# The second edge stage of a graph network: the product with Wo moved behind the next group's product and transposes, and a column of ones added to the edge moments

## What was changed

The product with Wo (`outp`) moves in TensorE's loop from right behind the transposes (`turn`) to behind `product` and `sums`. The tile `ye` gets one more column, set to 1.0 once, and the edge moments and the column sums come from one product per tile, with 97 columns, in place of two with 96 and 1. The scatter takes the first 224 columns. TensorE waits once for the column to be set.

```diff
@@ scatter
-                                        rows[b][:, j, :], None, bounds_check=top,
+                                        rows[b][:, j, 0:YW], None, bounds_check=top,
@@ second edge stage
-            ye = tb("ye", [P, TG, YW])
+            ye = tb("ye", [P, TG, YW + 1])
@@ gram
                         for j in range(TG):
-                            pe.matmul(psT[0:DE, at:at + DE], em[b][:, j, :], ye[b][:, j, D:YW],
-                                      start=(j == 0), stop=(j == TG - 1))
-                        for j in range(TG):
-                            last = pe.matmul(psT[0:DE, at + DE:at + DE + 1], em[b][:, j, :], ones[:, :],
+                            last = pe.matmul(psT[0:DE, at:at + DE + 1], em[b][:, j, :], ye[b][:, j, D:YW + 1],
                                              start=(j == 0), stop=(j == TG - 1))
@@ TensorE's body
                         staged(GROUPS, turn, t, -2)
-                        staged(GROUPS, outp, t, -2)
                         product(*t)
                         staged(GROUPS, sums, t, 1)
+                        staged(GROUPS, outp, t, -2)
                         staged(GROUPS, gram, t, -1)
                         edges(*t)
                         staged(GROUPS, lambda *m: look_up(pe, *m), t, LEAD)
                     sums(*unit(0))
+                    pe.wait_ge(primed, 1)
                     pipeline(pe, GROUPS, body, peel=2)
@@ VectorE, before its loop
                     dve.memset(e_gram[:, :], 0.0)
+                    for b in range(NB):
+                        dve.memset(ye[b][:, :, YW:YW + 1], 1.0)
                     dve.memset(eT[NB - 1][:, GE - 1:GE], 0.0).then_inc(primed, 1)
```

## What the kernel has to compute

```
x_t = scatter_mean(x1[src] @ W2 + b2, dst)            # second layer, for rows that are a destination
x2  = relu(layer_norm(x1 + x_t, g2, be2))
y   = x2 @ Wo + bo                                     # the product with Wo
e_aggr = segment_sum(edge_attr, dst) / max(cnt, 1)     # 96 columns
h = concat([x, e_aggr, u]) @ V1 + c1 ; batch norm over all rows
# batch norm needs the moments of e_aggr: its Gram matrix and its column sums
```

## Baseline

| what | value |
|---|---|
| time, median of 3 runs | 1687.3 us (1683.73 to 1694.85) |
| profiled execution: own time, span | 1676.21 us, 1674.1 us |
| TensorE busy over the span | 1395.7 us (83%) |
| VectorE, ScalarE, GpSimd busy | 1266.5 (76%), 1114.2 (67%), 704.2 us (42%) |
| mean granted TensorE clock | 0.929 |
| products with Wo, first and last start | 366.0 us, 864.1 us |
| gathers in both edge stages, mean of one | 958 ns and 997 ns |

### Its profile

How to read it: one execution, slowest core, us unless ns; L and a number is a source line. 1 busy time by engine, 2 the same in 40 slices (tenths; PEclk the granted TensorE clock), 3 DMA queues, 4 the chain that set the end, 5 groups by cost and what they waited for, 6 DMA issues and landing times. The chain is left out here.

```text
span 1674.1 us, 37733 instructions
## 1 busy us (share of the span) xinstructions
PE 1395.7 (83%) x9169; PEld 1230.2 (73%) x9169; DVE 1266.5 (76%) x4825; ACT 1114.2 (67%) x3112; POOL 704.2 (42%) x687
## 2 busy tenths in 40 slices
PE   1788887668888788888846888869999999999998
PEld 0555565457766676677745766759999999999998
DVE  4677776546567756757738999939999999999997
ACT  0344443646666756757637999917888888888887
POOL 2777776067677767767750000002222222222221
PEclk9999999997889958969967999969999999999999
DMA  2788888254444434434319999734444444444441
GB/s 63 251 286 306 300 300 287 63 142 127 123 130 131 131 102 128 135 119 130 109 51 380 345 348 348 263 128 172 175 177 177 176 176 176 176 176 176 176 177 60
DMA packets 185176, 309.58 MB, mean 185 GB/s; under 512 B 48236, under 2 KB 116708, under 8 KB 182162
## 3 DMA queue, kind: packets, MB, share of 16 engines
q1 hardware_dynamic: 150508, 239.02, 41.8%
q0 software_dynamic: 21952, 43.39, 8.7%
q10 hardware_dynamic: 12666, 26.61, 4.1%
HBM read 207.79 MB, written 106.16 MB: 188 GB/s over the span
## 5 line engine op out<-in xcount | busy, mean ns | idle before, releaser
L1492 POOL TENSOR_TENSOR hb_d<-F_d,c_bc 128x640 f32<-128x640 f32 (+1 forms) x79 | 121.4, 1537 | 664.4 <-DVE F_d L1606 664.4
L507 POOL DMA_INDIRECT xg_b<-x_by_slot,idx_b x196 | 187.7, 958 | 134.1 <-ACT idx_b L499 67.4
L507 POOL DMA_INDIRECT xg_a<-in_x,idx_a x196 | 195.5, 997 | 72.5 <-issue 56.1
L519 POOL DMA_INDIRECT y_e_by_node<-ye_b,pidx_b x196 | 195.5, 997 | 65.9 <-issue 63.8
L1552 ACT ACTIVATE aH_d<-psH_d,bn_shift,bn_scale 128x320 f32<-128x320 f32 x314 | 182.4, 614 | 60.9 <-ACT o_d L1575 36.8
L1336 PE MATMUL psG<-H_c 128*128 128x225 f32 (+1 forms) x782 | 171.2, 366 | 57.3 <-ACT H_c L1307 57.3
L1336 PEld LDWEIGHTS psG<-H_c 128*128 128x128 f32 (+1 forms) x782 | 143.9, 192 | 84.6 <-ACT H_c L1307 55.2
L1534 PE MATMUL psO_d<-v,aH_d 128*128 128x128 f32 x1564 | 193.7, 279 | 1.1 <-ACT aH_d L1552 1.1
L1534 PEld LDWEIGHTS psO_d<-v,aH_d 128*128 128x128 f32 x1564 | 189.0, 191 | 1.6 <-issue 1.2
L1575 ACT ACTIVATE o_d<-v_d,nmr_d,r_d 128x128 f32<-128x128 f32 x391 | 159.3, 482 | 40.9 <-DVE nmr_d L1648 40.9
L1307 ACT ACTIVATE H_c<-H_c,h_s,h_r 128x128 f32<-128x128 f32 x391 | 158.5, 481 | 0.0
(11 more groups left out here) (221 smaller groups left out, 3879.3 us busy)
## 6 DMA issues: line engine op xcount, KB each, us to landing
y_e_by_node<-fill_ye SPq DMA_DIRECT2D x23, 1904.0 KB
F_c<-y_e_by_node SPq DMA_DIRECT2D x78, 560.0 KB, 4.9
F_d<-y_e_by_node SPq DMA_DIRECT2D x78, 560.0 KB, 4.0
xb_c<-in_x SPq DMA_DIRECT2D x78, 320.0 KB, 3.7
xb_d<-in_x SPq DMA_DIRECT2D x78, 320.0 KB, 2.8
out<-o_d ACTq DMA_DIRECT2D x78, 320.0 KB, 2.2
x_by_slot<-x_a SPq DMA_DIRECT2D x49, 256.0 KB, 5.6
x1r_b<-x_by_slot SPq DMA_DIRECT2D x49, 256.0 KB
```

The lines of the kernel that those rows point to most:

```text
L507: pool.indirect_dma_start(rows[b][:, j, :], None, table, bass.IndirectOffsetOnAxis(ap=idx[b][:, j:j + 1], axis=0)).then_inc(gat[b], 16)
L519: pool.indirect_dma_start(table, bass.IndirectOffsetOnAxis(ap=idx[b][:, j:j + 1], axis=0), rows[b][:, j, :], None, bounds_check=top, oob_i ...
L1492: pool.tensor_tensor(hb[b][0:pr, 0:rr, :], F[b][0:pr, 0:rr, 0:D], bc(c2_bc[0:pr, :], pr, rr), ALU.add).then_inc(hb_done, 1)
```

## Measured

New time over old: 1.042, so slower.

The change makes the kernel slower: 1758.7 us median against 1685.5 us, a ratio of 1.042 with an interval of 1.038 to 1.047. The forecast was 1679 us. The profiled execution took 1755.88 us (span 1753.8 us). All of the loss arises in the second edge stage: from the first scatter to the last it took 495.5 us before (375.9 to 871.4 us) and takes 578.1 us after (375.5 to 953.6 us), 82.6 us more. What follows the stage takes 800.2 us, and 802.7 us before.

A forecast was written before the change was run, and what follows sets the result against it. GpSimd's indirect issues were taken as the stage's main bound, TensorE's loop where its clock is low. Gains of 10 us and 1 to 2 us, partly eaten by a new ring, gave 1687 - 8 = 1679 us, range 1665 to 1692.

The forecast's parts named there:

- GpSimd sets the best pace of the stage, eight indirect issues in 10.3 us per group: Edge stage: four gathers and four scatters per 512 edges, each 0.996 us plus about 0.3 us issue, take at least 10.3 us.
- The most that could be gained: Where GpSimd starved: late indices, some 10 us hidden in the gathers' issue and 6.5 us before the last scatters, 36 us at most.
- The products with ones and the wait for x2T leave TensorE: TensorE's loop: sheds 22.3 us of products and 43.4 us of waiting over 27 groups, worth something only where GpSimd starved.
- A new ring of roughly 9 us at full clock by my estimate, 12 at half, so it eats part of the gain in the slow stretches: The later product with Wo delays VectorE's addition of bo, ahead of reciprocal, normalization and next transposes; eats part of the gain.
- gains of 11 to 12 us: A third of the first 30 us of GpSimd's starving, 10 us, plus 1 to 2 us ahead of the last scatters.
- The strongest way to the other side: The ring outlasts GpSimd's 10.3 us by 0.7 us in all 49 groups: 1721 us; slower by over 1% had chance 0.06.
- fast and slow stretches: Edge stage: at TensorE clock 0.92 GpSimd makes 40 issues in 50 us; at 0.72 only 32, with TensorE's loop the limit.

## Review

### Why the prediction was wrong

**The measured cause.** Moving the product with Wo behind the product with W2 and the next group's transposes closes a ring. VectorE waits for TensorE at the addition of bo. TensorE waits for VectorE at the product with W2, because that writes psZ, and VectorE has to read psZ first to form v, the input of the normalization, for the group before. Every group has to go round this ring once, and TensorE works at half clock in most of its part. The time per group, from one addition of bo to the next, grows from a mean of 10.83 to 12.42 us over 39 groups. From the first to the last of the 49 additions it took 497.3 us before and takes 579.7 us after, 82.4 us more; the two profiled executions differ by 79.7 us and the medians by 73 us. With only the move the kernel took 1775.8 us, with only the column of ones 1692.5 us, and with the whole change but VectorE's addition one group later, which opens the ring, 1649.1 us.

**GpSimd sets the best pace of the stage, eight indirect issues in 10.3 us per group: right.** The working took the scatters' 0.996 us for all eight. The gathers of this stage took 0.958 us, which gives 10.2 us. With the addition one group later VectorE no longer waited there, and GpSimd idled for little but the 0.3 us of issue: 313 issues in 400 us, 10.2 us per eight. The most that could be gained was put at 36 us. In that run the medians differ by 35 us, but the profiled executions by 24.0 us, so that the two figures lie so close is in part luck.

**The products with ones and the wait for x2T leave TensorE: right, but worth nothing with the ring closed.** The wait for x2T fell from 43.4 to 1.7 us. TensorE then waited elsewhere: 50.5 us for VectorE's v and 43.6 us for the sum of the moments, from 400 to 800 us. With the column of ones alone the kernel took 1692.5 us against 1684.3 us.

**"A new ring of roughly 9 us at full clock by my estimate, 12 at half, so it eats part of the gain in the slow stretches": this is the step that failed.** In the sum the ring costs 3 to 4 us, since the sum counts gains of 11 to 12 us and ends with 8 us. Measured, the ring costs far more: the changed kernel took 1758.7 us, and 1649.1 us with the ring opened. That there would be a ring was foreseen, its members weren't. The prediction led it from the addition of bo through the reciprocal, the normalization and the next transposes. The longer way stays on VectorE: the sum of the moments, the search, two scans and v all stand behind the addition, 5.95 us to the next product with W2. TensorE's part, that product, eight transposes and the product with Wo, took 7.10 us in the same group, mostly at half clock, which makes 13.05 us. With eight useless transposes per group put into TensorE's idle time it ran at full clock and took 4.40 us in one group; two whole rounds took 10.25 and 10.82 us. So even at full clock the ring is about as long as GpSimd's pace and leaves no slack. The mean was 12.42 us, not between 9 and 12. The strongest way to the other side was named, the ring outlasting GpSimd's pace by 0.7 us per group; it was 2.1 us.

**The clock was taken as given: the second half of the miss.** The sum took fast and slow stretches as they were before. The clock depends on the order of the work. Two groups of the kernel before, then two of the one after, by windows (start and end, length, TensorE busy, clock, DMA share, GB/s), show what the clock did in each:

```profile
538.08:547.32 9.24, 7.32 (x70) 1.00 0.46 127
...
721.07:735.86 14.79, 13.28 (x70) 0.50 0.43 133
```

```profile
601.55:614.60 13.05, 9.65 (x60) 0.75 0.38 103
...
712.84:726.23 13.39, 12.06 (x60) 0.50 0.37 108
```

Before, a group at half clock throughout took 14.79 us, but of 38 groups only 4 ran so, and 9 ran at 0.97 or more. After, of 38 groups 3 are at half clock throughout and none is above 0.86: the clock is half where the ring needs TensorE (in the group from 601.55 us it was 0.98 to 1.00 during VectorE's part and 0.50 from 610 to 613 us), and a mean clock of 0.75 (13.05 us) costs nearly as much as 0.50 (13.39 us). From 400 to 800 us the mean fell from 0.82 to 0.73. The eight useless transposes per group raised it to 0.96 and brought the kernel from 1758.7 to 1687.6 us, with the ring still whole. So the loss needs both: a ring without slack, and a clock that is low in TensorE's part of it. Taking either away removes the loss. Opening the ring gives the most, 1649.1 us.

### What to carry to other kernels

Before a step is moved later in an engine's order, find who waits for it, then list every step that stands behind that wait on the other engine, needed or not, until something comes back to the first engine; add up the whole round at half TensorE clock, and compare it with the pace that holds now. If it has no slack, let the other engine take the moved result one group later: here that turned a loss of 4.2% into a gain of 2.4%. And don't count on TensorE's clock staying as it is when the order of its work and its waits changes.

### What the runs showed of the hardware

In the changed kernel TensorE's granted clock fell to half again and again from 376 to 861 us, where TensorE's longest single wait for another engine was 2.7 us. It was at 0.98 to 1.00 in stretches of 3 us with 1.4 to 1.7 us of work, and at 0.50 in one while TensorE was busy throughout: it trails the work. With 1.04 us of added work per group it stayed at 1.00 from 601 to 616 us. The Trainium skill, page "TensorE: Matmul & The Clock Gate", section "A second HAM failure mode: psum-queue depth-cycling", tells of a kernel in which frequent short idle times between groups of products make the clock swing between its two levels; these traces agree, with 0.50 and 1.00 in turn inside one group of 13.05 us.

Much idle time isn't needed for a low clock: the kernel before was at half clock through a group of 14.79 us with TensorE busy for 13.28 us of it. Why it stayed low there isn't explained by these runs.
